# Output projections of batches 2 to 5 behind the last expert, gates in their PSUM banks, products of batch 4 on GpSimd

**Trace summary.** One profiled execution on the slowest core, in us unless ns is written; L12 is line 12 of the kernel. 1 busy time (PEld: TensorE's weight loads), 2 busy tenths in 40 slices (PEclk: granted clock), 3 DMA queues, 4 the chain that ended last, 5 costly groups with the idle time before them and its releaser, 6 DMA issues.

```text
span 380.1 us, 5577 instructions
## 1 busy us (share of the span) xinstructions
PE 292.1 (77%) x1910; PEld 248.7 (65%) x1910; DVE 349.2 (92%) x494; ACT 178.4 (47%) x396; POOL 253.0 (67%) x282
## 2 busy tenths in 40 slices
PE   0858348467954599698997999999999979988750
PEld 0746338466944588697987687866969766667320
DVE  5968999999998899999999999999999969996596
ACT  3558375644462051512123557576664376952040
POOL 2099986685200777777774497788777637768991
PEclk9957859785995699899999999999999998999655
DMA  7499999000000111111111964233342231139745
GB/s 189 101 208 226 257 310 276 16 0 0 3 0 0 47 54 56 51 58 49 58 50 41 298 177 121 76 100 102 96 119 71 64 103 50 41 110 367 214 129 166
DMA packets 62107, 42.33 MB, mean 111 GB/s; under 512 B 5689, under 2 KB 58750, under 8 KB 62078
## 3 DMA queue, kind: packets, MB, share of 16 engines
q1 hardware_dynamic: 57470, 32.45, 32.8%
q0 software_dynamic: 4608, 9.51, 7.4%
HBM read 18.65 MB, written 23.30 MB: 110 GB/s over the span
## 4 chain that ended last, share of the span: by engine, by line
PE 44%; DVE 22%; ACT 10%; POOL 9%; issue 7%; SPq 4%; DMA 3%; DVEq 0%; ACTq 0%; POOLq 0%
PE banks L1063 12%; PE banks L1030 8%; PE banks L1021 8%; POOL prod L1445 6%; PE banks L1044 5%; PE banks L917 4%; DVE score L518 3%; ACT flat L1342 3%; POOL last_rows L1515 2%; DVE prod L342 2%; DVE qkv_h L767 2%; SPq L359 2%; DVE prod L331 2%; PE banks L896 2%; PE banks L1089 1%
## 5 line engine op out<-in xcount | busy, mean ns | idle before, releaser
L1479 POOL DMA_INDIRECT slot_rows<-rows_all,scatter_at x64 | 61.5, 961 | 45.2 <-DVE scatter_at L655 26.0
L1515 POOL DMA_INDIRECT expert_rows<-flat,to_at x70 | 69.0, 986 | 27.9 <-issue 17.8
L342 DVE TENSOR_TENSOR prod<-score,banks 128x2048 f32<-128x2048 f32 x28 | 61.9, 2265 | 0.0
L1063 PE MATMUL banks<-c_identf,prod 128*128 128x128 f32 x448 | 51.8, 278 | 2.2 <-DVE prod L342 2.2
L1445 POOL TENSOR_TENSOR prod<-rows_all,block_kv 128x64 f32<-128x64 f32 (+3 forms) x64 | 48.3, 793 | 7.7 <-DVE score L518 7.7
L1063 PEld LDWEIGHTS banks<-c_identf,prod 128*128 128x128 f32 x448 | 50.8, 145 | 2.5 <-DVE prod L342 2.5
L1021 PE MATMUL banks<-flat 128*128 128x512 f32 (+1 forms) x96 | 39.0, 550 | 7.4 <-ACT flat L1342 5.2
L1030 PE MATMUL banks<-flat 128*128 128x128 f32 x320 | 37.0, 275 | 0.0
L1030 PEld LDWEIGHTS banks<-flat 128*128 128x128 f32 x320 | 36.8, 192 | 0.3
L1021 PEld LDWEIGHTS banks<-flat 128*128 128x128 f32 x96 | 17.9, 196 | 27.2 <-issue 17.4
L917 PE MATMUL banks<-wx,qkv_h 128*128 128x128 f32 x192 | 26.3, 292 | 5.5 <-DVE xn_all L559 3.9
(11 more groups left out here) (226 smaller groups left out, 633.4 us busy)
## 6 DMA issues: line engine op xcount, KB each, us to landing
slot_rows<-prod SPq DMA_DIRECT2D x20, 264.0 KB, 7.6
flat<-slot_rows SPq DMA_DIRECT2D x16, 264.0 KB, 3.5
expert_rows<-prod SPq DMA_DIRECT2D x8, 512.0 KB, 6.0
xn_all<-in_x SPq DMA_DIRECT2D x4, 512.0 KB, 4.9
last_rows<-prod SPq DMA_DIRECT2D x4, 512.0 KB, 8.0
flat<-in_w SPq DMA_DIRECT2D x16, 128.0 KB, 2.3
qkv_h<-expert_rows SPq DMA_DIRECT2D x4, 512.0 KB, 6.6
prod<-expert_rows SPq DMA_DIRECT2D x4, 512.0 KB, 9.4
```

The lines of the kernel that those rows point to most:

```text
L342: return eng.tensor_tensor(value_pair(a // 2)[:, a % 2, :].rearrange("p (g h d) -> p g h d", g=H, h=H), p.rearrange("p h g -> p g h").unsq ...
L1063: i = M.matmul(head_bank(s, p)[:, a * P:(a + 1) * P], value_pair(p)[:, a % 2, g * D:(g + 1) * D], C["identf"][:], is_transpose=True, start ...
L1479: Q.indirect_dma_start(slots_d, bass.IndirectOffsetOnAxis(ap=scatter_at[:, k, n:n + 1], axis=0), z2x[:, h, s, part], None, element_offset= ...
L1515: Q.indirect_dma_start(expert_d if e < E - 1 else last_d, bass.IndirectOffsetOnAxis(ap=to_at[:, e % 3, a:a + 1], axis=0), ye[:, e % 2, a, ...
```

**Old kernel.**

- time, median of 3 runs: 381.26 us (380.75 to 383.2)
- profiled execution: 381.95 us, its span 380.1 us
- busy: PE / DVE / ACT / POOL: 292.1 / 349.2 / 178.4 / 253.0 us
- chain that ended last, by engine: PE 44%, DVE 22%, ACT 10%, POOL 9%
- last expert's ten scatters on GpSimd: start at 338.25 us
- last work on VectorE: ends at 377.45 us
- granted TensorE clock, mean: 0.877

**Task.**

```python
xn = _layernorm(x)
s = _L0_attn_ref(xn, Wq, bq, Wdown, bdown, Wup, bup, Wout, bout)
g = _silu(_L0_ffn_ref(xn, ...))
x = x + s * g

def _L0_attn_ref(x, ...):
    q, k, v = ...                                   # (B, T, 16 heads, 8), rope on q and k
    att = einsum('bthd,btgd->bthg', q, k) / sqrt(8) # 16 x 16 scores inside one token
    out = einsum('bthg,btgd->bthd', softmax(att), v)
    return out.reshape(B, T, D) @ Wout + bout

def _L0_ffn_ref(...):
    h1 = hidden_states + proj                       # a causal attention over the batches
    fc1 = gelu(einsum('ech,ehf->ecf', xt, moe_w1))  # xt: rows of each expert's slots
    fc2 = einsum('ecf,efh->ech', fc1, moe_w2)
    return h1 + moe_out                             # the gated rows, scattered back to tokens
```

**Change tried.** The output projections of batches 2 to 5 are no longer made between experts and copied by ScalarE to SBUF. They follow the last expert, each into a PSUM bank of its own (`ATTENTION_BANK`), as do those of 6 and 7; that of batch 7 is made whole and no longer in two halves. VectorE multiplies the gate into that bank and adds x from there. The second half of batch 4's score products goes to GpSimd, ahead of its first read of the slots. The rows are dealt out anew: TensorE sums rows 2 and 3 (before: 2), GpSimd 0 and 1 (before: 5, 6 and 3), VectorE 4 to 7 (before: 4, 0, 1 and 7); GpSimd gates batches 0 and 1, VectorE the rest. Stores are of whole batches.

```diff
--- before.py
+++ after.py
@@ -56,7 +56,7 @@
 OWN_VALUES = 6
 
 KEYS_AMID = ((3,), (4,), (5, 6, 7))
-POOL_SCORES = {5: 0, 6: 2}
+POOL_SCORES = {4: None, 5: 0, 6: 2}
 BANKS = 3
 
 ORDER = [i // 2 + i % 2 * (E // 2) for i in range(E)]
@@ -70,22 +70,21 @@
 EXPONENTIAL_AFTER = {1: 4, 3: 5, 5: 6, 6: 7}
 COPY_AFTER = {0: 6}
 TURN_AT = {1: 3, 3: 4, 4: 5}
-OUT_AFTER = {0: 2, 2: 3, 4: 4, 6: 5}
 SUMS_AFTER = {1: 3, 3: 4, 4: 5}
 V_AFTER = {0: 4, 2: 5, 4: 6, 6: 7}
 Q_AFTER = {0: 6, 2: 7}
 
-PE_ROWS, POOL_ROWS, DVE_ROWS = (2,), (5, 6, 3), (4, 0, 1, 7)
-BASE_ORDER = (4, 5, 0, 6, 1, 3, 7, 2)
-READ_ORDER = (4, 5, 0, 1, 6, 2, 3, 7)
-SILU_ORDER = (4, 5, 0, 1, 6, 2, 3, 7)
-POOL_GATES, DVE_GATES = (5, 3), (4, 0, 1, 2)
+PE_ROWS, POOL_ROWS, DVE_ROWS = {2: 0, 3: 6}, (0, 1), (4, 5, 6, 7)
+BASE_ORDER = (4, 5, 6, 7, 0, 1, 2, 3)
+READ_ORDER = (4, 0, 5, 1, 6, 2, 7, 3)
+SILU_ORDER = (4, 5, 0, 6, 1, 7, 2, 3)
+POOL_GATES, DVE_GATES = (0, 1), (4, 5, 2, 3, 6, 7)
+STORE_ORDER = (4, 5, 0, 2, 3, 1, 6, 7)
+ATTENTION_BANK = {2: 1, 3: 2, 4: 3, 5: 4, 6: 7, 7: 5}
 
 ZEROS = S + S // TOPK
 
-LAST_OUT = (4, 5)
-
-OUT_USES = ("k0", "k1", "k2", "k3", "t0", "o0", "k4", "t1", "o1", "k5", "k6", "k7", "t2", "o2", "t3", "o3", "t4", "t5", "o4", "o5", "r6", "t7", "o6")
+OUT_USES = ("k0", "k1", "k2", "k3", "t0", "o0", "k4", "t1", "o1", "k5", "k6", "k7", "t2", "t3", "t4", "t5", "r6", "t7", "o6")
 
 
 def build(nc, x, wq, bq, wdown, bdown, wupk, wupv, wout, bout, ln1w, ln1b, ln2w, ln2b,
@@ -410,20 +409,14 @@
             def store(s):
                 sp.dma_start(out[s].rearrange("(a p) d -> p a d", p=P), xr[:, s]).then_inc(y_out[s % 2], 16)
 
-            for s in SILU_ORDER:
+            for s in STORE_ORDER:
                 if s in POOL_GATES:
                     sp.wait_ge(W["pool_res"], POOL_GATES.index(s) + 1)
-                    store(s)
-                elif s in DVE_GATES:
+                else:
                     sp.wait_ge(W["res_done"], DVE_GATES.index(s) + 1)
-                    store(s)
-            sp.wait_ge(W["res_done"], len(DVE_GATES) + 1)
-            store(S - 2)
-            for p in range(2):
-                sp.wait_ge(W["res_done"], len(DVE_GATES) + p + 2)
-                sp.dma_start(out[S - 1].rearrange("(a p) d -> p a d", p=P)[:, 2 * p:2 * p + 2], xr[:, S - 1, 2 * p:2 * p + 2]).then_inc(y_out[1], 16)
-            sp.wait_ge(y_out[0], 16 * (S // 2))
-            sp.wait_ge(y_out[1], 16 * (S // 2 + 1))
+                store(s)
+            for par in range(2):
+                sp.wait_ge(y_out[par], 16 * (S // 2))
 
 
         @block.vector
@@ -760,26 +753,15 @@
                 dve.wait_ge(W["row_sum"], 2 * DVE_ROWS.index(s) + 2)
                 V.tensor_tensor(yb[:, s], yb[:, s], rows_before(s)[:, :, 0, :], ALU.add).then_inc(W["row_done"], 1)
 
-            def residual_of(s, at, attention, nth):
-
-                tiles = slice(at.start // D, at.stop // D)
+            def gated(s):
+
+                attention, nth = bank[ATTENTION_BANK[s]], DVE_GATES.index(s) + 1
+                dve.wait_ge(W["attn_ready"], s + 1)
                 dve.wait_ge(W["silu_done"], silus(s))
-                V.tensor_tensor(v_all[:, s, at], v_all[:, s, at], attention, ALU.mult).then_inc(W["gate_done"], 1)
+                V.tensor_tensor(attention, attention, v_all[:, s], ALU.mult).then_inc(W["gate_done"], 1)
                 dve.wait_ge(W["gate_done"], nth)
                 dve.wait_ge(W["tail_in"], 16)
-                V.tensor_tensor(xr[:, s, tiles], xr[:, s, tiles], v_all[:, s, at].rearrange("p (a d) -> p a d", d=D), ALU.add).then_inc(W["res_done"], 1)
-
-            def gated(s):
-                dve.wait_ge(W["attn_done"], s + 1)
-                residual_of(s, slice(0, T), k_all[:, s], DVE_GATES.index(s) + 1)
-
-            def gated_late():
-                dve.wait_ge(W["attn_ready"], S - 1)
-                residual_of(S - 2, slice(0, T), bank[OUT_BANK], len(DVE_GATES) + 1)
-
-            def gated_last(p):
-                dve.wait_ge(W["attn_ready"], S + p)
-                residual_of(S - 1, slice(2 * p * D, 2 * (p + 1) * D), bank[LAST_OUT[p]][:, 0:2 * D], len(DVE_GATES) + 2 + p)
+                V.tensor_tensor(xr[:, s], attention.rearrange("p (a d) -> p a d", d=D), xr[:, s], ALU.add).then_inc(W["res_done"], 1)
 
             dve.wait_ge(W["zero_out"], 16 * 2 * CT)
             dve.wait_ge(W["zero_rows"], 16 * ZEROS)
@@ -810,16 +792,12 @@
                 row_base(s)
             for p in range(2):
                 normalize_last(p)
-            for s in DVE_ROWS[:2]:
+            for n, s in enumerate(DVE_ROWS):
                 row_last(s)
-            gated(DVE_GATES[0])
-            for s in DVE_ROWS[2:]:
-                row_last(s)
-            for s in DVE_GATES[1:]:
+                if n:
+                    gated(DVE_GATES[n - 1])
+            for s in DVE_GATES[len(DVE_ROWS) - 1:]:
                 gated(s)
-            gated_late()
-            for p in range(2):
-                gated_last(p)
 
 
         @block.tensor
@@ -1082,37 +1060,29 @@
                 i.then_inc(W["rows_turned"], 1)
 
             def attention_out(s):
-                pe.wait_ge(W["rows_kept"] if s == OWN_VALUES else W["ao_done"], 1 if s == OWN_VALUES else s + 1)
-                out_bank_free(f"o{s}")
-                M.matmul(bank[OUT_BANK].rearrange("p (a d) -> p a d", a=TT), C["ones1"][:], C["bout"][:].unsqueeze(1).broadcast_to([1, TT, D]), start=True, stop=False)
+                pe.wait_ge(W["rows_kept"] if s == OWN_VALUES else W["ao_done"], 1 if s == OWN_VALUES else s + 1 + (s == S - 1))
+                dst = bank[ATTENTION_BANK.get(s, OUT_BANK)]
+                if dst is bank[OUT_BANK]:
+                    out_bank_free(f"o{s}")
+                M.matmul(dst.rearrange("p (a d) -> p a d", a=TT), C["ones1"][:], C["bout"][:].unsqueeze(1).broadcast_to([1, TT, D]), start=True, stop=False)
                 for a in range(TT):
-                    i = M.matmul(bank[OUT_BANK][:, a * D:(a + 1) * D], k_all[:, s, a * P:(a + 1) * P], C["wout"][:], start=False, stop=(a == TT - 1))
+                    i = M.matmul(dst[:, a * D:(a + 1) * D], k_all[:, s, a * P:(a + 1) * P], C["wout"][:], start=False, stop=(a == TT - 1))
                 i.then_inc(W["attn_ready"], 1)
 
             def tail_start(s):
 
-                M.matmul(bank[PE_ROWS.index(s)].rearrange("p (a d) -> p a d", a=TT), C["identf"][:], xn_all[:, :, s, :], start=True, stop=False)
+                M.matmul(bank[PE_ROWS[s]].rearrange("p (a d) -> p a d", a=TT), C["identf"][:], xn_all[:, :, s, :], start=True, stop=False)
 
             def tail_base(s):
 
                 pe.wait_ge(moe_in[s], 16)
                 for k in range(TOPK):
-                    M.matmul(bank[PE_ROWS.index(s)].rearrange("p (a d) -> p a d", a=TT), C["identf"][:], rows_before(s)[:, :, k, :], start=False, stop=False)
+                    M.matmul(bank[PE_ROWS[s]].rearrange("p (a d) -> p a d", a=TT), C["identf"][:], rows_before(s)[:, :, k, :], start=False, stop=False)
 
             def tail_sum(s):
 
                 pe.wait_ge(last_in[s], 16)
-                M.matmul(bank[PE_ROWS.index(s)].rearrange("p (a d) -> p a d", a=TT), C["identf"][:], yb[:, s], start=False, stop=True).then_inc(W["tail_sum"], 1)
-
-            def last_bias(p):
-                pe.wait_ge(W["ao_done"], S - 1 + p)
-                M.matmul(bank[LAST_OUT[p]][:, 0:2 * D].rearrange("p (a d) -> p a d", a=2), C["ones1"][:], C["bout"][:].unsqueeze(1).broadcast_to([1, 2, D]), start=True, stop=False)
-
-            def attention_out_last(p):
-                pe.wait_ge(W["ao_done"], S + p)
-                for a in range(2):
-                    i = M.matmul(bank[LAST_OUT[p]][:, a * D:(a + 1) * D], k_all[:, S - 1, (2 * p + a) * P:(2 * p + a + 1) * P], C["wout"][:], start=False, stop=(a == 1))
-                i.then_inc(W["attn_ready"], 1)
+                M.matmul(bank[PE_ROWS[s]].rearrange("p (a d) -> p a d", a=TT), C["identf"][:], yb[:, s], start=False, stop=True).then_inc(W["tail_sum"], 1)
 
             project_v(1)
             project_k(1)
@@ -1135,8 +1105,6 @@
             pe.wait_ge(W["row_diff"], PE_SCORES)
             for e in range(E):
                 expert(e)
-                if e in OUT_AFTER:
-                    attention_out(OUT_AFTER[e])
                 if e in V_AFTER:
                     project_v(V_AFTER[e])
                 if e in Q_AFTER:
@@ -1145,19 +1113,22 @@
                     sum_values(SUMS_AFTER[e], 0)
                     sum_values(SUMS_AFTER[e], 1)
             pe.wait_ge(W["part_kept"], PARTS * E)
+            attention_out(2)
+            attention_out(3)
             q_read(S - 2)
-            for s in PE_ROWS:
-                tail_start(s)
+            attention_out(4)
+            tail_start(2)
             turn_rows(S - 2)
             turn_sums(S - 1)
+            attention_out(5)
             for p in range(2):
                 sum_values(S - 1, p)
-            for s in PE_ROWS:
-                tail_base(s)
```

(19 more changed lines are left out.)

**Forecast.** TensorE's in-order matmuls were taken to pace the experts and VectorE to end the tail. Scatters about 6 us sooner plus some 4 us in the tail gave 371.5 us, half clock 376 us; predicted 372.5 us, range 369 to 378.

**Effect.** The kernel now needs 0.95% less time.

The changed kernel took 378.42 us (median of 4 runs, 378.04 to 378.97), the kernel before in the same comparison 382.23 us: ratio 0.9905, 95% interval 0.988 to 0.993. The profiled run took 378.27 us, its span is 376.5 us (before: 380.1 us). The forecast was 372.5 us, 369 to 378 us.

What follows compares the result with a forecast made beforehand.

Steps and rivals of the forecast that it cites:

- the sum of the forecast: Whole kernel: last scatters about 6 us sooner and some 4 us in the tail, 10 us in all, 371.5 us.
- the two terms of the forecast: Experts: GpSimd's last scatters start about 6 us sooner; tail behind them: some 4 us of gain with TensorE at full clock.
- TensorE's matmuls pace the experts, and four projections leave them, 8.6 us.: Experts, 212 to 337 us: waits run through TensorE's matmuls; four output projections of 2.14 us leaving free 8.6 us.
- GpSimd can hand on 8.1 us less 2 us.: Experts: GpSimd follows only by its idle 6.24 + 1.83 = 8.1 us; its next product pair waits about 2 us longer.
- its second term: GpSimd in the experts: the next product pair must wait until VectorE has read the new one, about 2 us later.
- The tail gains 4 us with TensorE at full clock, nothing at the half clock; the first is likelier.: Tail, ended by VectorE: some 4 us gained at full clock, 371.5 us; almost nothing at half clock, 376 us; leaning to full.
- The half-clock case: Tail: at half clock, projections of batches 6 and 7 and row sums queue to about 368 us; 376 us in all.
- the tail's 4 us: Tail: cheaper gates, against two row sums more and waits for TensorE's sums, gain some 4 us at full clock.
- The 17 us: VectorE's tail: the present gates need some 17 us, six whole-batch gates with PSUM operands about 8.3 us.
- A gate product with a PSUM operand takes 0.68 us, with both operands in SBUF beside GpSimd 1.74 us.: VectorE's gates in the tail: 0.68 us per product with a PSUM operand, 1.74 us with both in SBUF beside GpSimd.
- VectorE keeps up, for it loses half a product of batch 4.: Experts: VectorE keeps up with TensorE because half a product of batch 4 goes to GpSimd.

**Why the prediction was wrong: two of its gains ended at another limit.**

**Main cause.** The change gained 3.8 us (382.23 to 378.42 us) where the sum of the forecast had 10, because TensorE's work that left the expert loop was paid again behind the last expert, in good part at 1.2 GHz, and became the limit of the end. TensorE worked from 333.0 to 368.2 us with pauses of about 1 us in all; from 335.5 to 344 us its granted clock was 0.50; its last value sums ended at 357.9 us against 349.8 us before. Between the experts and that point it had taken 10.1 us before and took 24.9 us now: 8.6 us of the 14.8 us more are the four projections at full clock, and the other 6 us are the half clock (an estimate: 25 us at a mean clock of 0.73 lose 6.7 us). With only the one-row bias products replaced by products of 128 rows, order and number of products unchanged, the clock stayed at 1.00 up to 358 us and the kernel took 375.23 us instead of 378.42 us. With the value sums put ahead of the four projections it took 375.58 us, with no work left out; TensorE then had its first row sum in hand 3 us sooner after the experts, and the granted clock (0.89 against 0.80 in the mean) accounts for all of it. With most of the four projections left out the kernel took 375.59 us. So three quite different ways to relieve TensorE give back the same 2.8 to 3.2 us, and no more.

**Second cause.** Behind TensorE stood the rows of the last expert, and they came later than forecast. The prediction said that GpSimd's last scatters would start about 6 us sooner; they started 3.4 us sooner (338.25 to 334.82 us). When batch 4's products went back to VectorE on top of the sums-first order, the scatters started at 331.45 us and the kernel took 373.39 us, 2.2 us less than 375.58 us. With both repairs it is at 373.4 us, near the 372.5 us of the forecast: 3 us and 2 us of the gain stood behind these two limits. The last 1 us is not assigned; in that run TensorE's queue was the limit once more (VectorE waited 3.56 us for a gate that hangs on the first row sum, with the clock at 0.57 from 350 to 354 us), and what more a shorter queue would give was not tried.

In the two terms of the forecast, from the profiled runs: the last scatters were to start 6 us sooner and started 3.4 us sooner; from there to the end 4 us were to be gained and 0.2 us were (41.9 us before, 41.7 us now). With the value sums first that second stretch took 39.1 us, 2.8 us less than before.

Step by step:

- *TensorE's matmuls pace the experts, and four projections leave them, 8.6 us.* Right in mechanism, too large in size. TensorE came out of the experts 6.7 us sooner (339.7 to 333.0 us), and 5.7 us of that are the four projections: with them alone put back it came out at 338.7 us. In the last expert TensorE waited 2.00 us for ScalarE, which was busy with the exponentials of batch 7; before, a projection had filled that time and the wait was 0.36 us.
- *GpSimd can hand on 8.1 us less 2 us.* The form of the sum was right, its second term too small. The next product pair started 2.8 us later than before and not 2 (218.55 against 215.79 us), and from its start to the last scatters GpSimd took 116.3 us instead of 122.5 us: 6.2 us less, where its two waits had been 8.1 us. So 8.1 us less 2.8 us and less 1.9 us, 3.4 us. Of the 1.9 us, 1.0 us is the pair of batch 6, which took 10.02 us instead of 9.01 us; it took 10.0 us in every kernel with half of batch 4's products on GpSimd and 9.0 us in the three without. Why was not tested.
- *The tail gains 4 us with TensorE at full clock, nothing at the half clock; the first is likelier.* This is the step that failed. The half-clock case was priced (TensorE's queue until about 368 us, 376 us in all) and it came out for TensorE: the first row sum ended at 367.4 us. But it was priced where the kernel before had it, in the last projections, behind the pause of 3.9 us; there the clock was at 1.00 now (354 to 368 us). It fell at about 335 us instead, after 2 us of projections, and TensorE was busy throughout. The price of the projections behind the experts was never set against the value sums that follow them in the same queue: 8.6 us of them at full clock, and they took 4.0 us instead of 2.14 us each for batches 3 and 4. So the term that failed is the tail's 4 us: it measured 0.2 us. The 17 us from which part of it was taken is the stretch from 360.7 to 377.4 us, with two row sums of 1.75 us in it; the gate work alone was 13.6 us, against 8.3 us in the changed kernel, and VectorE makes four row sums in both.
- *A gate product with a PSUM operand takes 0.68 us, with both operands in SBUF beside GpSimd 1.74 us.* Right: 0.69 to 0.70 us each in the changed kernel, with GpSimd at work during the second of them; with the projections of batches 2 to 5 kept in SBUF the same product took up to 1.76 us beside GpSimd and 0.69 us after GpSimd had ended. The Trainium skill, page "SBUF — State Buffer", section "Who interferes with whom", says that a VectorE instruction with two SBUF inputs contends with a GpSimd instruction that reads SBUF and one with at most one SBUF input, outside its two-port modes, does not; the trace agrees.
- *VectorE keeps up, for it loses half a product of batch 4.* Right: its last value product ended at 338.7 us (before 344.4), and the sums on TensorE were taken up only at 350 us. Moving the product to GpSimd was more than VectorE needed, and it held GpSimd back: with that half back on VectorE the last scatters started at 331.4 us instead of 334.8 us, and GpSimd waited for the last experts again.

What the gain is made of: with the four projections alone put back between the experts the kernel took 380.2 us. Moving them, with the PSUM operand that this gives to four gates, is worth 1.8 us; the other 2.0 us come from the rest of the change, the new deal of rows, gates and stores and the products on GpSimd together, which were not taken apart. With only the products of batch 4 back on VectorE ten runs lay between 372.1 and 381.2 us, too far apart to tell.

**What to carry to other kernels.**

Work that is moved along the engine that sets the pace is not saved; it only pays as far as it fills time in which that engine waits, so write down the engine's whole queue from the new place to the end before counting a gain. Price that queue at either level of the clock, and try other orders of it: the same products in another order were worth 2.8 us here, and the granted clock accounts for it. And when an engine with slack hands its surplus to another, look at the receiver's idle time over the whole stage: here GpSimd's gap of 8 us at the start was free, but the buffer that the product used was not, and that cost the end 2 us, visible only once TensorE's queue was shorter.

**What was not expected of the hardware.**

TensorE's clock fell from 2.4 to 1.2 GHz (granted 1.00 to 0.50) while TensorE was busy without a pause, about 2 us into a series of projections (0.9 us of pause ahead of it) that begin with a product of one row over 512 columns. Between the experts the same projection never brought it down (2.14 us each, at 1.00). With the one-row products made products of 128 rows the clock held at 1.00 through the whole series, behind the same pause. With the one-row products as they were it fell in each of the four kernels that had the whole series there, but not at the same place: in the first projection of the changed kernel, in the second with batch 4's products back on VectorE, in the third with the value sums ahead, in the fourth with both. The projections of batches 6 and 7 (359.6 and 364.3 us), which begin with the same one-row product but stand between products of 128 rows, ran at 1.00. So a one-row product alone does not bring the clock down, and rows, gaps and data of the products were not varied one by one. The Trainium skill, page "TensorE: Matmul & The Clock Gate", section "What's actually happening", says that the gate is set by how busy the array has been recently. Read with the profile's busy share for "busy", that rule would have kept the clock up here, and the trace does not agree: busy 8.50 of 8.50 us, granted 0.50. A busy share of 100% in the profile does not vouch for the clock.

The two kernels with batch 4's products back on VectorE spread over 9 us (372.14 to 381.19 us) and 7 us (372.6 to 379.74 us), where the others spread over 1 to 4 us. The kernel before, which also has these products on VectorE, spread over 2.7 us, so their place alone does not do it. In the first of the two the time went with the mean granted clock: 372.14 us at 0.900, and 380.4 to 381.2 us at 0.873 to 0.882. Why was not tested.
